# Finer steps for ScalarE and VectorE, halved first raw unit, later W product, one statistics chain for the last row block

## The edit

The two ordered programs of ScalarE and VectorE get four steps for each part of a unit instead of one, for all units from the first on, and the single activities (a sum, a degree, a factor, a high or low part of y, one bank's copy or spill) have their own tables. The order of loads is redrawn. The first raw unit is loaded in halves, with two nats between them. TensorE waits only for y_hi ahead of a tile's first products, and the W product of a row block stands behind the whole even unit instead of ahead of its last quarter. The last half units run column half by column half, and the last block has one variance, root and shift for four tiles. The dummy products at the start go from 30 to 35.

```diff
-LOAD_AT = [1, 2, 4, 4, 6, 7, 7, 7, 10, 10, 11, 11, 11, 11, 13, 13, 15, ...]       # after unit n; nats from 7
+SUB = 4
+PARTS = [(n, h) for n in range(W0) for h in range(4 if n < 2 else 2)]
+STEPS = SUB * len(PARTS)
+TRANSFERS = [(0, 0), (0, 1), (1, 0), (1, 1)] + [(n, None) for n in range(2, UNITS)]
+LOAD_AFTER = [0, 0, 1, 5, 5, 6, 7, 8, 9, 10, 10, 12, 13, 13, 14, 16, 16, 17, 17, ...]   # after transfer j; nats from 4
-XS_AFTER = [3, 8, 10, 12, 12, 17, 25, 26, 35, 35, 36, 39, 42, 42, 45]
+XS_AFTER = [6, 8, 14, 17, 19, 22, 30, 31, 35, 36, 42, 49, 49, 49, 49]
-COPY_AT = [2, 11]
-SPILL_AT = [1, 10, 18, 28, 41, 60, 81]
+COPY_AT = [32, 37, 47, 47, 74, 74, 74, 77]
+SPILL_AT = [34, 41, 41, 43, 67, 68, 68, 71, 97, 97, 100, 107, ...]
...
             for now in range(STEPS):
-                if now in COPY_AT:
-                    copy_out(COPY_AT.index(now))
-                for m in summed_at(now):
-                    sum_nat(m)
-                for i in made_at(MAKE_AT, now):
-                    make(i)
+                for i in at_step(COPY_AT, now):
+                    copy_out(i // ROWBLOCKS, i % ROWBLOCKS)
+                for i in at_step(SUM_AT, now):
+                    sum_nat(BY_ACT[i])
+                for i in at_step(ROOT_AT, now):
+                    root_of_degrees(i)
+                for i in at_step(HIGH_AT, now):
+                    hi_of_y(i)
...
-                round_part(FROM + now // 2, now % 2)
+                if now % SUB == SUB - 1:
+                    round_part(*PARTS[now // SUB])
...
             for q in range(NB):
                 n = W0 + 2 * q
-                round_part(n + 1, 1)
                 if q:
                     hi_of_z(q - 1)
+                round_part(n + 1, 1)
+                if q > 1:
+                    normalise(q - 2)
...
-                if q:
-                    normalise(q - 1)
-            for h, (a, b) in enumerate(HALVES):
-                root_of_var(NB - 1, h, a, b)
+            normalise(NB - 2)
+            root_of_var(NB - 1)
+            normalise(NB - 1, *HALVES[0])
...  VectorE, after the last units
-            residual(NB - 1, *HALVES[0])
-            statistics(NB - 1, *HALVES[0])
-            add_last(1)
-            variance(NB - 1, *HALVES[0])
-            normalise_last(0)
-            residual(NB - 1, *HALVES[1])
-            statistics(NB - 1, *HALVES[1])
-            variance(NB - 1, *HALVES[1])
-            normalise_last(1)
+            add_last(1, 0)
+            take_shift(last - 1)
+            residual(last, *HALVES[0])
+            statistics(last, *HALVES[0])
+            add_last(1, 1)
+            aggregate(last, *HALVES[0])
+            for t in range(*HALVES[1]):
+                residual(last, t, t + 1)
+                statistics(last, t, t + 1)
+                aggregate(last, t, t + 1)
+            variance(last)
+            take_shift(last)
+            normalise_last()
...  TensorE
                 for i in order(n):
-                    if i == TB - 1 and e is not None:
-                        turn(e)
...
-                        pe.wait_ge(y_ready, jt + 1)
+                        pe.wait_ge(yhi_ready, jt + 1)
...
                         nc.tensor.matmul(z[s][c][:, :], y_hi, lo[:, a:a + RB], start=False, stop=False)
+                        if first and c == 0:
+                            pe.wait_ge(y_ready, jt + 1)
                         done = nc.tensor.matmul(z[s][c][:, :], y_lo, hi[:, a:a + RB], start=False, stop=closes)
...
+                if e is not None:
+                    turn(e)
...  multiply_last: for c in range(CT) is now the outer loop, for i in range(TB) the inner
+                        elif r and c and i == 2:
+                            turn_last(1, 0)
...
-            warm(30)
+            warm(35)
```

More of the change, by code:

```diff
@@ L54 @@
 SUMMED_BLOCKS = (6, 7)
-DEGREES_AT = OPENS[7]
+DEGREES_AT = OPENS[-1]
 SUMS = (4, 6)
@@ L146 @@
[L146 to L158, removed]
+SUB = 4
+PARTS = [(n, h) for n in range(W0) for h in range(4 if n < 2 else 2)]
+STEPS = SUB * len(PARTS)
+TRANSFERS = [(0, 0), (0, 1), (1, 0), (1, 1)] + [(n, None) for n in range(2, UNITS)]
+LOAD_AFTER = [0, 0, 1, 5, 5, 6, 7, 8, 9, 10, 10, 12, 13, 13, 14, 16, 16, 17, 17, 18, 18, 20, 21, 21, 21, 24, 25, 25,
+              25, 27, 28, 29, 30, 30, 30, 33, 34, 35, 37, 37, 38, 38, 38, 40, 40, 40, 41, 44, 45, 45, 45, 46, 47, 47,
+              48]
@@ L175 @@
-COPY_AT = [2, 11]
-SPILL_AT = [1, 10, 18, 28, 41, 60, 81]
-COLUMNS_AT = [29, 31, 35, 35, 37, 40, 61, 64, 64, 65, 67, 69, 71, 73, 75, 77, 79]
-COLUMN_UNITS = [n for n in range(W0) if pass_of(n) in SUMS and n != OPENS[SUMS[0]]]
[L179 to L186, removed]
-XS_AFTER = [3, 8, 10, 12, 12, 17, 25, 26, 35, 35, 36, 39, 42, 42, 45]
+BY_ACT = [m for m in range(len(NATS)) if m not in BY_VECTOR]
+SUM_AT = [0, 0, 0, 8, 10, 17, 48, 48, 58, 60, 72, 77, 84, 89, 97, 111, 112, 121, 133, 133, 146, 147, 150, 155, 169,
+          179, 179, 179, 196, 202, 205, 224, 225, 229, 242, 251, 251, 251, 273, 278, 287, 296, 300, 308, 313, 314,
+          326, 329, 329, 336, 361, 364, 366, 369, 378, 386, 386, 392]
@@ new lines @@
+ROOT_AT = [0, 18, 54, 61, 78, 89, 119, 123, 133, 161, 179, 210, 242, 251, 302, 314, 339, 385, 392]
+HIGH_AT = [6, 23, 57, 65, 88, 94, 120, 124, 133, 169, 183, 232, 245, 258, 312, 316, 342, 397, 397]
+COPY_AT = [32, 37, 47, 47, 74, 74, 74, 77]
+BY_DVE = sorted([*BY_VECTOR, *HALVED])
+COLUMN_UNITS = [n for n in range(W0) if pass_of(n) in SUMS and n != OPENS[SUMS[0]]]
+SUM_V_AT = [0, 0, 8, 11, 13, 45, 46, 56, 56]
+DEGREE_AT = [1, 14, 51, 59, 77, 88, 105, 117, 133, 155, 177, 210, 235, 250, 297, 314, 336, 381, 392]
@@ new lines @@
+FACTOR_AT = [1, 16, 51, 59, 83, 90, 114, 118, 133, 165, 177, 214, 236, 250, 308, 314, 338, 387, 395]
+LOW_AT = [7, 20, 53, 63, 84, 90, 115, 123, 134, 168, 183, 228, 236, 253, 313, 323, 343, 397, 397]
+SPILL_AT = [34, 41, 41, 43, 67, 68, 68, 71, 97, 97, 100, 107, 142, 147, 147, 147, 196, 197, 197, 197, 269, 271, 272,
+            279, 357, 360, 362, 362]
+COLUMNS_AT = [153, 166, 173, 176, 194, 200, 268, 277, 289, 299, 303, 318, 322, 327, 337, 350, 350]
+DEGREES_STEP = 363
+W_STEP = SUB * PARTS.index((W0 - 2, 0))
@@ L193, with at_step @@
+def at_step(table, step):
+    return [i for i, at in enumerate(table) if at == step]
 FIRST_USE = [min(n for n in range(UNITS) if any(jt == t for _, jt in subtiles(n))) for t in range(N // P)]
@@ L252, in build @@
         raw_loaded = [sem(f"raw_loaded{s}") for s in range(RAW_SLOTS)]
-        first_raw = [sem(f"first_raw{i}") for i in range(4)]
+        first_raw = [sem(f"first_raw{i}") for i in range(2)]
         second_raw = sem("second_raw")
@@ L377, in _, with load_raw @@
         def _(sp):
-            def load_raw(n):
+            def load_raw(n, part=None):
                 if n >= RAW_SLOTS:
@@ L390, in load_raw @@
                     src = at[half * B + jt // T][:, jt % T * R:(jt % T + 1) * R]
[L391 to L396, removed]
+                    if part is not None:
+                        loaded = first_raw[part] if n == 0 else raw_loaded[s] if part else second_raw
+                        sp.dma_start(raw_at(n, part * HALF, HALF),
+                                     src[:, part * HALF:(part + 1) * HALF]).then_inc(loaded, 16)
                     else:
@@ L430, in _ @@
             load_xs(0)
[L431 to L440, removed]
+            for j, (n, part) in enumerate(TRANSFERS):
+                load_raw(n, part)
+                for i in at_step(XS_AFTER, j):
+                    load_xs(1 + i)
+                for i in at_step(LOAD_AFTER, j):
+                    load_nat(FIRST + i)
                 if n == 42:
@@ L450, in _ @@
                 q = e % ROWBLOCKS * TB
-                for h, (a, b) in enumerate([(0, TB)] if e < NB - 1 else HALVES):
-                    if e < NB - 1:
-                        sp.wait_ge(normed, TB * (e + 1))
+                for a, b in [(0, TB)] if e < NB - 1 else HALVES[::-1]:
+                    if a == 0:
+                        sp.wait_ge(normed, TB * e + b)
                     else:
-                        sp.wait_ge(normed_v, b)
+                        sp.wait_ge(normed_v, TB // 2)
                     sp.dma_start(out[e // ROWBLOCKS][:, q + a:q + b, :],
@@ L487, in round_part @@
                 if n == 0:
-                    act.wait_ge(first_raw[h], 16)
+                    act.wait_ge(first_raw[h // 2], 16)
                 elif n == 1 and h < 2:
@@ L527, in hi_of_y, with root_of_degrees, copy_out @@
                                          scale=dinv[:, t:t + 1]).then_inc(yhi_ready, 1)
-            def make(i):
+            def root_of_degrees(i):
                 a, b = GROUPS[i]
                 take_root(i, deg[:, :], 0, b - a)
-                hi_of_y(i)
-            def copy_out(i):
+            def copy_out(i, s):
                 half, _ = PASSES[i]
@@ L539, in copy_out @@
                     act.wait_ge(nat_summed_v, by_vector(LAST_THERE))
```

(173 more changed lines are left out.)

16 lines of the change are left out of this document (2 added, 14 removed).

## What the kernel has to compute

```python
deg = jnp.sum(adj_matrix, axis=1)
dinv = (deg + 1.0) ** (-0.5)
aug = dinv[:, None] * (adj_matrix + jnp.eye(n, dtype=adj_matrix.dtype)) * dinv[None, :]
gnn = jax.nn.relu(aug @ x @ weight)
x = x + gnn
out = (x - mean(x)) / jnp.sqrt(var(x) + 1e-5)      # over the last axis
```

## Baseline

| what | before |
|---|---|
| device time, median of 3 (lowest to highest) | 415.44 us (414.66 to 416.92) |
| the profiled execution's own time | 417.32 us |
| its span in the profile | 414.4 us |
| PE busy | 389.8 us (94%), 1820 instructions |
| DVE busy | 296.4 us (72%) |
| ACT busy | 288.1 us (70%) |
| DMA | 137.95 MB, mean 333 GB/s |

### Its profile

How to read it: one execution, slowest core, us unless ns; L and a number is a source line. 1 busy time by engine, 2 the same in 40 slices (tenths; PEclk the granted TensorE clock), 3 DMA queues, 4 the chain that set the end, 5 groups by cost and what they waited for, 6 DMA issues and landing times.

```text
span 414.4 us, 5198 instructions
## 1 busy us (share of the span) xinstructions
PE 389.8 (94%) x1820; PEld 322.2 (78%) x1820; DVE 296.4 (72%) x525; ACT 288.1 (70%) x403; POOL 23.4 (6%) x38
## 2 busy tenths in 40 slices
PE   8679997999999999999999989999999999999992
PEld 7557785778888888877888878887887887888792
DVE  3678665767967974568995788457678778777766
ACT  4577678877789977677968778767557457546711
POOL 0001000000000110100010110000000004020000
PEclk9899999999999999999999999999999999999998
DMA  8999999999999999999999998998983435367102
GB/s 284 420 419 423 418 419 418 421 419 421 418 421 421 418 421 418 421 420 413 403 409 407 416 411 329 415 402 307 328 331 105 168 135 179 127 183 266 59 0 102
DMA packets 30376, 137.95 MB, mean 333 GB/s; under 512 B 2576, under 2 KB 2576, under 8 KB 18704
## 3 DMA queue, kind: packets, MB, share of 16 engines
q1 hardware_dynamic: 30352, 137.64, 83.8%
HBM read 133.43 MB, written 4.19 MB: 332 GB/s over the span
## 4 chain that ended last, share of the span: by engine, by line
PE 29%; DMA 29%; DVE 17%; ACT 16%; issue 4%; SPq 3%; POOL 1%; DVEq 0%; ACTq 0%
DMA raw<-in_at 20%; DVE lo L646 8%; PE z L943 8%; PE z L945 7%; PE z L944 7%; ACT hi L495 7%; DMA xs<-in_x 5%; DMA early<-in_nat 4%; ACT natx L514 3%; ACT natx L568 2%; PE z L991 2%; DVE y_soon L760 2%; PE z L993 2%; PE z L992 2%; ACT early L514 1%
## 5 line engine op out<-in xcount | busy, mean ns | idle before, releaser
L646 DVE TENSOR_TENSOR lo<-raw,hi 128x1024 fp32r<-128x1024 f32 (+1 forms) x132 | 155.2, 1197 | 60.7 <-ACT hi L495 60.2
L495 ACT ACTIVATE hi<-raw 128x1024 fp32r<-128x1024 f32 (+1 forms) x132 | 132.3, 1025 | 59.4 <-PE z L945 40.9
L943 PE MATMUL z<-hi,y_soon 128*128 128x512 f32 x256 | 101.3, 396 | 11.8 <-DVE y_soon L702 5.6
L945 PE MATMUL z<-hi,y_soon 128*128 128x512 f32 x256 | 100.4, 392 | 0.0
L944 PE MATMUL z<-lo,y_soon 128*128 128x512 f32 x256 | 100.2, 391 | 0.0
L943 PE MATMUL z<-hi,y_late 128*128 128x512 f32 x248 | 97.3, 392 | 1.9 <-DVE lo L646 1.9
L944 PE MATMUL z<-lo,y_late 128*128 128x512 f32 x248 | 96.6, 390 | 0.0
L945 PE MATMUL z<-hi,y_late 128*128 128x512 f32 x248 | 96.5, 389 | 0.0
L514 ACT ACTIVATE natx<-natx 128x2048 f32<-128x2048 f32 (+3 forms) x44 | 64.5, 1468 | 7.7 <-DMA natx<-in_nat 7.5
L943 PEld LDWEIGHTS z<-hi,y_soon 128*128 128x128 f32 x256 | 48.4, 189 | 25.6 <-DVE lo L646 14.0
L943 PEld LDWEIGHTS z<-hi,y_late 128*128 128x128 f32 x248 | 46.6, 188 | 13.1 <-DVE lo L646 3.7
(11 more groups left out here) (66 smaller groups left out, 281.0 us busy)
## 6 DMA issues: line engine op xcount, KB each, us to landing
raw<-in_at SPq DMA_DIRECT2D x62, 1024.0 KB, 11.7
natx<-in_nat SPq DMA_DIRECT2D x29, 1024.0 KB, 12.9
early<-in_nat SPq DMA_DIRECT2D x20, 1024.0 KB, 17.3
xs<-in_x SPq DMA_DIRECT2D x16, 256.0 KB, 11.5
natx<-in_x SPq DMA_DIRECT2D x8, 512.0 KB, 9.4
out<-natx SPq DMA_DIRECT2D x7, 512.0 KB, 5.6
natx<-in_nat SPq DMA_DIRECT2D x4, 768.0 KB, 8.4
natx<-in_nat SPq DMA_DIRECT2D x4, 512.0 KB, 4.7
```

The lines of the kernel that those rows point to most:

```text
L495: nc.scalar.activation(split_at(hi, n, h * size, size), raw_at(n, h * size, size), ACT.Copy).then_inc(hi_ready, 1)
L646: nc.vector.tensor_tensor(split_at(lo, n, h * size, size), raw_at(n, h * size, size), split_at(hi_f, n, h * size, size), ALU.subtract).the ...
L943: nc.tensor.matmul(z[s][c][:, :], y_hi, hi[:, a:a + RB], start=opens, stop=False)
L945: done = nc.tensor.matmul(z[s][c][:, :], y_lo, hi[:, a:a + RB], start=False, stop=closes)
```

## A guess before measuring

The prediction took TensorE's stream of products to bound the kernel from 80 us on; start 4.0, W products 1.7 and end 0.3 summed to 6.0 us, of which 4.9 came off 415.4: 410.5 us, range 406.0 to 415.0.

## On the chip

The kernel now needs 2.6% less time.

| | before | after |
|---|---|---|
| device time, median of 4 (lowest to highest) | 416.18 us (414.66 to 417.02) | 405.28 us (404.96 to 405.78) |
| ratio, 95% interval | | 0.9743 (0.9709 to 0.9778) |
| span in the profile | 414.4 us | 403.4 us |
| PE / DVE / ACT busy | 389.8 / 296.4 / 288.1 us | 388.1 / 293.4 / 289.7 us |

The account below looks back on a forecast made before the run.

Parts of the forecast that it names:

- The start, 4 us from the order of the bytes: At the start: 3 MB less ahead of unit 12 removes most of the 2.9 us lo wait; start 4 us less.
- TensorE from 80 us on, nothing: From 80 us on TensorE hardly pauses, so gains come there only at the W products and behind the last product.
- The copies in single banks, 1.2 us: In the first pass: copies ahead of the next unit's rounding, in single banks, give back 1.2 of their 1.9 us.
- Waiting for y_hi alone and the five dummy products: At the start: y_hi alone gains 1.0 us over three waits, larger first piece takes 0.6 back; dummy products gain 0.5.
- The risk of one row tile's late nat, up to 1 us: At the start: row tile 3 gets its last nat 1 MB (2.4 us) later, costing up to 1 us.
- The W product, 1.7 us from its place: At the W products: placed behind the whole unit, they lose 1.7 of 1.9 us of waits for z's low part.
- The end, 0.3 us: Behind the last product: shorter last W product, one root for four tiles; normalisations end perhaps 0.3 us earlier.
- The caution: Whole kernel: 4.9 us taken instead of the summed 6.0, since the engines' new order can open unseen waits.
- The strongest way to the slower side: At several new row tiles: nats behind more raw units come late, TensorE waits 2.4 us three times, about 417.5 us.

## Looking back

### Why the prediction was wrong

The time was forecast at 410.5 us (406.0 to 415.0) and came out at 405.28: the direction was right, the size was not, and the mechanism was wrong for most of it. Measured in TensorE's lead at the start of a unit:

**The start, 4 us from the order of the bytes: this is the step that failed.** Measured up to the first row unit are 8.0 us. The prediction counted megabytes in front of unit 12 and said that 3 MB less would take away most of the longest wait, 2.9 us. That wait stood in unit 8, and behind it stood VectorE: the high part was ready at about 64 us, and VectorE came to its low part only at 69.14, after waiting for one row tile's sum and running its chain. With the old loads back and all else changed, unit 8 took 5.62 us instead of 8.66: the new programs, not the bytes, took that wait away. The main cause of the outcome is that the programs of ScalarE and VectorE and the order of the loads changed as a pair, so that what these engines wait for no longer holds up a rounding that TensorE is about to need. The runs show it from both sides: the changed kernel with the old loads took 437.9 us, the kernel before with the new loads 440.53 us, and only the pair 405.28. The two engines do not wait less for nats and sums. ScalarE waits 18.8 us for nats (9.7 before) and VectorE 16.5 us for sums of a row tile (4.3 before):

```profile
ACT natx L499 <- DMA natx<-in_nat: 10.1, 14, 2.0
ACT early L499 <- DMA early<-in_nat: 8.7, 8, 1.8
DVE deg L666 <- ACT natx L499: 12.8, 7, 4.0
DVE deg L666 <- ACT early L499: 3.7, 2, 3.6
```

But these waits now fall where they hold TensorE up no more: from 46 to 394 us the trace names next to no wait of it. The new tables need the chain from degrees to y in pieces: with the chain joined and the tables as they are, the kernel took 415.76 us, of which 5.4 us are lost at sums and chains between roundings up to unit 45 and 5.5 us at an x piece that then came too late. Which single entries of the tables win the 4.6 us at units 8 to 13 was not isolated: with the chain joined these units took 27.38 us against 27.20 (31.81 before), so there the positions do it, not the cut. Whether tables on the old coarse steps, fitted to the new loads, would win as much was not run, nor was the halved first unit alone.

**TensorE from 80 us on, nothing.** The prediction let it hardly pause there and counted only the W products and the end. From unit 10 (79.15 us before) to the first row unit its lead grew from 4.8 to 8.0 us, so 3.2 us were won in a stretch put at nothing; the waits of before of 1.1 us at 242.71 and 0.8 us at 289.15 are among them. That the lead at unit 10 is near the 4.0 us forecast for the start is luck: the terms it was added up from missed one by one.

**The copies in single banks, 1.2 us.** Unit 2 did start 3.9 us earlier, but with the banks in one piece at the old place it started at 25.91 us against 25.67. The gain at that place is not the banks'; in the whole time single banks are worth some 1 us or less (406.27 us without them, with overlapping runs).

**Waiting for y_hi alone and the five dummy products.** TensorE started at 12.21 us instead of 13.51. Executions of other runs with the same start put the gain lower: 12.42 to 12.81 us with the new start, 13.00 us with the old. The three waits for y, 5.6 us, are gone, but waits for lo took part of their place: 0.8 us at 12.21 and 2.0 us at 17.26, in the middle of unit 0, where 0.6 had been set against the larger first raw piece. The stretch at clock 0.83 was said to get shorter, by 0.5 us; in this trace it moved from 10:20 to 40:50, where it cost 1.75 us in unit 5 (7.19 us for that unit instead of 5.44), much as it had cost some 1.7 in unit 0. Neither edit was run alone.

**The risk of one row tile's late nat, up to 1 us.** Of the early lead of 4.4 us at unit 4, 3.3 were lost by unit 6: a wait of 2.4 us for lo at 45.43 and that slow stretch. The late nat is behind that wait: VectorE stands for it and sums it ahead of the rounding.

```profile
41.72 1.22 DVE L649 TENSOR_REDUCE natsum<-early 128x1 f32<-128x1024 f32 x1 [1.81 <-DMA early<-in_nat]
44.16 1.22 DVE L617 TENSOR_TENSOR lo<-raw,hi 128x1024 fp32r<-128x1024 f32 x1
45.43 0.50 PE L905 MATMUL z<-hi,y_soon 128*128 128x512 f32 x1 [2.40 <-DVE lo L617]
```

So the risk was seen but priced too low, and early gains were not what remained: with the banks in one piece and with the W product back at its old place TensorE was some 1.2 us ahead of the changed kernel at unit 8, and at unit 20 only 0.3 us ahead and 0.4 us behind.

**The W product, 1.7 us from its place.** The row units gave 3.0 us. With the place undone in the changed kernel they took the same 93.56 us, and so they did with the old loads, while the new loads in the kernel before took 96.72 us. So the new programs of ScalarE and VectorE in the row units do it. Which of their edits there is open: z's high part and, on VectorE, its low part now stand ahead of a rounding, and the normalisation one block later; the low part is what the W products of before waited for. The place alone, in the kernel before, gives 1.5 us. The two cover the same wait and do not add.

**The end, 0.3 us.** Nothing: from the start of unit 62 to the end it is 25.88 us before and 25.85 after. From the start of the last W product to the end of the last normalisation it is 5.70 us instead of 5.94, but TensorE comes to that product 17.43 us after the start of unit 62 instead of 17.13, and in between it changes twice more between half units and W products.

**The caution.** 1.1 us were taken off for waits that the new order might open, where the pair in fact closed nearly all that lay behind 46 us. The strongest way to the slower side, nats too late behind more raw units, is real: it is what the kernel before does with the new loads (42.6 us of ScalarE's waits for nats, 440.53 us). It did not happen because the sums had moved too.

### What to carry to other kernels

Where engines work through ordered programs, a wait for a tile names the last producer, not the cause: look at whether the producer's inputs were ready, and at what stood ahead of it in its own program. An order of loads and an order of sums are one table in two places; each alone cost 21 to 24 us here, and both together won 10.9, so change and time them as a pair and price a move in one only with the other held against it. Follow the lead unit by unit instead of adding up waits: 3.3 us won at the start were lost two units later, and two edits that cover the same wait count once.

### What the runs showed of the hardware

TensorE's slow stretch can come behind a pause in the middle of the kernel, not only at the start. In the changed kernel nine products of unit 5, behind a pause of 2.40 us at 45.43, ran at a wider spacing (most 0.43 us instead of 0.23), and the granted clock of 40:50 was 0.83 (full speed is 2.4 GHz, the other level 1.2). With the banks in one piece the pause there was of much the same length (2.31 us) and that window shows 1.00 with 34 records instead of 27, and unit 5 took 6.19 us: the same kind of pause does not always bring it.

From 10 to 240 us the DMA engines moved 403 to 426 GB/s in every slice of the page, in the kernels before and after alike; full DMA engines did not mean that TensorE waited for bytes. With loads and programs out of step they were not full. In the changed kernel with the old loads their share was 0.40 from 210 to 225 us (145 GB/s), and the issuing queue had put in nothing between 204.5 and 218.9 us, as it stood 14.4 us before a nat whose slot was not summed:

```profile
204.15 0.33 SPq L386 DMA_DIRECT2D raw<-in_at x1
218.88 0.33 SPq L403 DMA_DIRECT2D natx<-in_nat x1
```
